# A graph network in one kernel: the last edge stage's one-hot product turned round, and the layers' node phase re-ordered

## The chip, the cores and the metric

The kernel runs on one core of a Trainium2 chip. Times are device microseconds (us) of that core; the metric is the time of one execution. Engines are named as in the profile: PE is TensorE (PEld its weight loads), DVE is VectorE, ACT is ScalarE, POOL is GpSimd, SP is SyncE.

## What is computed

Four graph blocks run in a row over the same graph of 3,125 nodes and 103,125 edges, sorted by target node; features are 64 float32 numbers per node. Only the last two matter here.

```python
# third block: five SAGE layers
xj = x[src]
amax  = segment_max(xj, dst);  amean = segment_sum(xj, dst) / max(deg, 1)
x = silu(layer_norm(concat([amax, amean]) @ wl.T + bl + x @ wr.T) + x)
...
# fourth block (the last edge stage and what follows it)
msg = relu(x[src] + edge_attr_10 @ W_edge + b_edge)
agg = segment_sum(msg, dst)
out = batch_norm(relu(relu((x + agg) @ W1 + b1) @ W2 + b2))
```

## The kernel before

**Edges.** The edges are padded to 128 x 810 and cut into 30 chunks of 27 tiles of 128 edges. Each chunk needs the source rows of its edges. They come in two ways. POOL fetches most tiles with one indirect gather each (`Gathers.gather`, L232: 128 rows of 64 numbers out of `h_rows`, two buffers). The others are "picked": node rows lie on chip as three bfloat16 parts that add up to the float32 value (`parts`), DVE makes one-hot matrices for 25 groups of 125 nodes (`make_hots`, L254, a ring of 10), and PE multiplies them.

In the five layers 10 tiles are picked and 17 gathered. `lift` (L282) has the parts as stationary operand (64 columns) and streams 320 columns of one-hots, in two sides that write PSUM partitions 0 to 63 and 64 to 127; all three parts add up in PSUM. DVE then copies the result (`hold_lifted`, L289), PE transposes it five times (`stand`, L297), and ACT brings it with the gathered rows into the scan's layout (L1130, L1132). DVE makes two scans along the edges (L1170, maximum and sum), ACT writes the results out (L1138, L1141) and a DMA stores them.

In the last edge stage 6 tiles are picked and 21 gathered. `pick` (L265) has a one-hot tile as stationary operand (128 columns) and streams the 192 columns of the parts; DVE adds the three parts up (`add_parts`, L1540). In the middle of each chunk's picks, after group 8, `edges()` makes the edge terms from `attr` (11 rows, float32): 6 products into the picks' banks (L1593) and 21 into `ps_edge` (L1596). It first waits until DVE's `message` (L1547) has used the edge terms of the chunk before. `message` waits for the gathers. ACT takes ReLU of each half of the features into the PSUM tile of the scan (L1507, L1510), and DVE scans each half (L1555).

DVE's order in a chunk of the last stage is written out by hand, and work on the next chunk's one-hots lies between:

```python
hots_of(i + 1, 1 - k, g_next, 0, 5)
add_parts(i, k, g)
hots_of(i + 1, 1 - k, g_next, 5, 10)
message(i, k, g)
hots_of(i + 1, 1 - k, g_next, 10, 14)
scan(i, 0)
hots_of(i + 1, 1 - k, g_next, 14, 19)
scan(i, 1)
hots_of(i + 1, 1 - k, g_next, 19, NA)
```

**Nodes of a layer.** After a layer's edges, POOL gathers each node's last scan row in 25 indirect gathers of 125 rows (L1233), in 7 groups of up to 4. Sums that cross a partition's end are carried: `fix.turn`, a short scan, `fix.turn_back`, then `fix.bring` (L332) multiplies the carries to the nodes, group by group. PE transposes the node rows `hl` first (L1328). Then for each group DVE adds the carried sum (L354), makes `big`, scales, takes the maximum (L358, L1271, L1273, L1274); PE transposes the group (L1328), brings the carries of two groups ahead, and makes the two products, with `w_agg` and `w_self` (L1349). DVE adds the bias (L1254) and normalises in two halves. ACT takes SiLU into `hl` (L1307), and DVE splits `hl` into the three parts with four operations on all 1,600 numbers of a partition (`split_rows`, L243 to L246). The last nodes phase has the same carry and gathers (L1643, L354).

## Time and profile before

| | us |
|---|---|
| median of 3 runs | 7017.13 (7015.34 to 7019.69) |
| the profiled execution, its own time | 7024.85 |
| its span in the trace | 7023.0 |
| five layers, first gather to the end of the last node phase | 2076 to 5981 |
| last edge stage | 6081 to 6899 |
| last nodes phase | 6899 to 7023 |
| busy in the span: PE / DVE / POOL / ACT | 4787.8 / 5188.1 / 4902.4 / 2625.4 |

No engine is busy all through. Each stage has its own limit, and a stage is read by the wait that ends last in it. The busy time of PE is modelled, and starts of instructions are safer than their ends.

### The profile page before, as it was taken

What the parts mean: (1) busy time and instruction counts of PE and PEld (TensorE: products, weight loads), DVE (VectorE), ACT (ScalarE), POOL (GpSimd) and SP (SyncE); (2) the same over time, 40 slices, a digit from 0 to 9 for tenths busy, and PEclk for the clock granted to TensorE, in tenths of its full rate; (3) what the DMA queues carried; (4) which work ended last, traced back from release to release, by engine and by line L of the source; (5) the groups of instructions that cost most, each with busy time, mean ns of one, the idle gap of its engine ahead of it and who ended that gap; (6) DMA issues with size and microseconds to landing.
All of it is one profiled execution on the core that took longest, in us unless ns stands there. A gap on an engine that the chain in (4) does not pass through costs nothing. (4 is left out here: it accounts for less than half of the span.)

```text
span 7023.0 us, 153375 instructions
## 1 busy us (share of the span) xinstructions
PE 4787.8 (68%) x58704; PEld 4063.1 (58%) x58704; DVE 5188.1 (74%) x10261; ACT 2625.4 (37%) x1616; POOL 4902.4 (70%) x4182
## 2 busy tenths in 40 slices
PE   5121112111159997899969998899969997588895
PEld 5121112111147776677757776677757776588884
DVE  8555555555159997899969997899969997666663
ACT  0122222211015554355535554455535554233231
POOL 4588888888617776677757776677757775277773
PEclk9555555555569999899979998899979997688875
DMA  5566666666413333233323333233323332122230
GB/s 236 100 102 105 93 93 102 104 94 94 62 37 111 121 121 105 78 119 111 121 62 121 120 119 98 86 111 121 119 64 121 119 111 93 33 77 76 77 80 26
DMA packets 439125, 691.07 MB, mean 98 GB/s; under 512 B 215328, under 2 KB 320828, under 8 KB 418008
## 3 DMA queue, kind: packets, MB, share of 16 engines
q0 software_dynamic: 231696, 178.11, 16.9%
q1 hardware_dynamic: 180948, 214.85, 11.6%
q10 hardware_dynamic: 26382, 296.81, 10.7%
q8 instruction: 59, 0.97, 0.1%
q14 instruction: 40, 0.33, 0.0%
HBM read 298.07 MB, written 391.20 MB: 98 GB/s over the span
## 5 line engine op out<-in xcount | busy, mean ns | idle before, releaser
L232 POOL DMA_INDIRECT sage_edges_got<-h_rows,all_index x2550 | 2633.7, 1033 | 1095.5 <-issue 1084.8
L282 PE MATMUL sage_edges_ps_feat<-sage_edges_hots,all_parts 125*64 125x320 bf16 x45000 | 3123.7, 300 | 141.8 <-DVE sage_edges_hots L254 141.3
L282 PEld LDWEIGHTS sage_edges_ps_feat<-sage_edges_hots,all_parts 125*64 125x64 bf16 x45000 | 2530.8, 110 | 711.9 <-DVE sage_edges_hots L254 192.0
L254 DVE TENSOR_SCALAR sage_edges_hots<-all_picked_src,all_node_id 125x1280 bf16<-125x1280 f16 x3750 | 1886.9, 566 | 132.3 <-PE sage_edges_ps_feat L282 71.4
L929 POOL DMA_INDIRECT table<-scatter_sums,scatter_to_row x810 | 1371.6, 1693 | 312.2 <-issue 191.9
L232 POOL DMA_INDIRECT last_edges_got<-h_rows,all_index x630 | 609.5, 967 | 325.8 <-issue 325.8
L883 PE MATMUL scatter_ps_pick<-all_curv_part,scatter_turned_hot 125*128 125x25 bf16 x2430 | 70.1, 182 | 1030.2 <-DVE scatter_turned_hot L782 1030.2
L1138 ACT ACTIVATE sage_edges_both<-sage_run_max 128x1728 f32<-128x1728 f32 x150 | 497.8, 3319 | 675.7 <-DVE sage_run_max L1170 662.6
L1141 ACT ACTIVATE sage_edges_both<-sage_run_sum 128x1728 f32<-128x1728 f32 x150 | 495.6, 3304 | 495.7 <-DVE sage_run_sum L1170 495.7
L883 PEld LDWEIGHTS scatter_ps_pick<-all_curv_part,scatter_turned_hot 125*128 125x128 bf16 x2430 | 67.1, 104 | 1035.8 <-DVE scatter_turned_hot L782 1035.8
L1170 DVE TENSOR_TENSOR_SCAN sage_run_sum<-sage_edges_mask_sum,sage_edges_ps_work 128x1792 f32<-128x1792 bf16 x150 | 582.9, 3886 | 5.1
L1170 DVE TENSOR_TENSOR_SCAN sage_run_max<-sage_edges_mask_max,sage_edges_ps_work 128x1792 f32<-128x1792 bf16 x150 | 582.9, 3886 | 5.2
L265 PE MATMUL last_edges_ps_pick<-all_parts,last_edges_hots 125*128 125x192 bf16 x4500 | 446.1, 268 | 71.6 <-DVE last_edges_msg L1540 44.6
L819 DVE TENSOR_TENSOR scatter_to_row<-all_src_f,scatter_diff 128x27 int32<-128x27 f32 x30 | 5.6, 187 | 648.4 <-POOLq L933 648.2
L265 PEld LDWEIGHTS last_edges_ps_pick<-all_parts,last_edges_hots 125*128 125x128 bf16 x4500 | 425.0, 108 | 89.4 <-issue 51.0
L898 PE MATMUL scatter_ps_sum<-scatter_rows,scatter_same 128*128 128x129 f32 x1620 | 252.3, 331 | 283.1 <-DVE scatter_rows L846 275.3
L898 PEld LDWEIGHTS scatter_ps_sum<-scatter_rows,scatter_same 128*128 128x128 f32 x1620 | 246.7, 245 | 286.0 <-issue 286.0
L751 ACT ACTIVATE scatter_gate<-scatter_gate 128x1728 f32<-128x1728 f32 x30 | 49.3, 1643 | 944.3 <-DVE scatter_gate L838 944.3
L254 DVE TENSOR_SCALAR last_edges_hots<-all_picked_src,all_node_id 125x768 bf16<-125x768 f16 x750 | 295.5, 432 | 144.3 <-PE last_edges_ps_pick L265 129.5
L1132 ACT ACTIVATE sage_edges_ps_work<-sage_edges_got 128x1088 f32<-128x1088 f32 x150 | 316.2, 2108 | 152.3 <-DMA sage_edges_got<-h_rows,all_index 152.3
L1125 ACT ACTIVATE sage_edges_mask_max<-all_keep_big 128x1792 bf16 (+1 forms) x150 | 254.7, 1698 | 108.5 <-ACT sage_edges_both L1141 108.4
L1233 POOL DMA_INDIRECT sage_agg<-scan_rows,all_end_row x125 | 157.0, 1256 | 163.0 <-POOLq L1103 100.2
(311 smaller groups left out, 4888.6 us busy)
## 6 DMA issues: line engine op xcount, KB each, us to landing
scan_rows<-sage_edges_both ACTq DMA_DIRECT2D x150, 1728.0 KB
all_picked_src<-by_tile SPq DMA_DIRECT2D x180, 320.0 KB
sage_edges_got<-h_rows,all_index POOLq DMA_INDIRECT x2550
first_rows<-prep_zero SPq DMA_DIRECT2D x30, 877.5 KB
scatter_filled<-first_rows SPq DMA_DIRECT2D x30, 877.5 KB, 16.3
scatter_tile_src<-by_tile SPq DMA_DIRECT2D x30, 864.0 KB
scatter_rows<-in_edge SPq DMA_DIRECT2D x30, 864.0 KB, 10.0
sum_rows<-last_edges_both ACTq DMA_DIRECT2D x30, 864.0 KB
```

The lines of the kernel that those rows point to most:

```text
L232: pool.indirect_dma_start(got[:, k, i, :], None, rows, bass.IndirectOffsetOnAxis(ap=index[:, k, i:i + 1], axis=0)).then_inc(self.gathered[ ...
L254: nc.vector.tensor_scalar(hots[:, (k * NA + a) % RING, :], tile_src[0:NB, k, PICKED - self.xt:PICKED, :].rearrange("b t e -> b (t e)"), no ...
L265: ins = nc.tensor.matmul(ps_pick[:, k % buffers, j // PAIR, j % PAIR * 3 * D:(j % PAIR + 1) * 3 * D], hots[:, (k * NA + a) % RING, j * P:( ...
L282: ins = nc.tensor.matmul(ps_feat[side * D:(side + 1) * D, q, 0:SPAN], parts[:, a, s, :], hots[:, (k * NA + a) % RING, at:at + SPAN], start ...
L898: ins = nc.tensor.matmul(ps_sum[:, j % 3, i * RW:(i + 1) * RW], same[:, k, j * GR + i, :], rows[:, k, j * GR + i, :], start=True, stop=True)
L929: pool.indirect_dma_start(tables[at % NT], bass.IndirectOffsetOnAxis(ap=to_row[:, k, i:i + 1], axis=0), sums[:, k, i, :], None, compute_op ...
L1125: nc.scalar.activation(mm3, bc(keep_big[:, bass.ds(i, 1), :], [P, D, W1]), ACT.Copy).then_inc(masks, 1)
L1132: nc.scalar.activation(in3[:, :, 1:1 + source_rows.tp], got[:, k, :, :].rearrange("p t f -> p f t"), ACT.Copy).then_inc(source_rows.used[k ...
L1138: nc.scalar.activation(both[:, :, 0:D].rearrange("p t f -> p f t"), max3[:, :, 1:W1], ACT.Copy).then_inc(rows_ready, 1)
L1141: nc.scalar.activation(both[:, :, D:2 * D].rearrange("p t f -> p f t"), sum3[:, :, 1:W1], ACT.Copy).then_inc(rows_ready, 1)
L1170: v.tensor_tensor_scan(out[:], mask[:], turned, 0.0, keeps, joins).then_inc(scanned, 1)
L1233: pool.indirect_dma_start(agg[:, a, :], None, scan_rows, bass.IndirectOffsetOnAxis(ap=end_row[:, a:a + 1], axis=0)).then_inc(ends_got[i], 16)
```

## The change

Four things are changed.

1. Last edge stage: 8 tiles are picked and 19 gathered. The one-hot product is turned round as in the layers (`lift_whole`: parts stationary, 512 columns of one-hots streamed, two sides in one PSUM bank). The edge terms of these 8 tiles are two products of 512 columns into the same bank; 19 products go to `ps_edge`. DVE copies the bank (`hold_whole`), PE transposes it four times (`stand_whole`), ACT takes ReLU of these tiles from PSUM in separate instructions. `msg` has only the 19 gathered tiles.
2. Layers, edges: the last group's products are ordered so that the first bank is ready early, and `hold_lifted` is two copies of half the size; `stand` starts with the first half.
3. Layers, nodes: ACT copies all brought carries to SBUF (`take`), PE makes all seven `bring` groups in a row ahead of the aggregate's work, the `w_self` products start each bank ahead of their turn (`begin`, after one zero product), DVE has four operations per group and one over all nodes ahead of them, and the first part of the split is a SiLU of ACT.
4. The node gathers (layers and last) fetch 128 rows, not 125; `end_row` has 128 rows.

```diff
-PICKED_LAST = 6
-PAIR = 2
+PICKED_LAST = 8
+SIDE_LAST = PICKED_LAST // 2
...
+    def lift_whole(self, pe, nc, ps_feat, hots, parts, c, k, middle):
+        pe.wait_ge(self.picked, c + 2)
+        for a in range(NA):
+            pe.wait_ge(self.hot_made, c * NA + (a + 1))
+            for s in range(3):
+                for side in range(2):
+                    at = side * SIDE_LAST * P
+                    ins = nc.tensor.matmul(ps_feat[side * D:(side + 1) * D, 0:SIDE_LAST * P], parts[:, a, s, :],
+                                           hots[:, (k * NA + a) % RING, at:at + SIDE_LAST * P],
+                                           start=(a == 0 and s == 0), stop=(a == NA - 1 and s == 2))
+            ins.then_inc(self.hot_used, 1)
+            if a == MIDDLE:
+                middle()
+    def hold_whole(self, dve, nc, ps_feat, feat, c):
+        dve.wait_ge(self.hot_used, c * NA + (NA + RING))
+        nc.vector.tensor_copy(feat[:], ps_feat[:, 0:SIDE_LAST * P]).then_inc(self.picked, 1)
+    def stand_whole(self, pe, nc, feat, ps_rows, ident, c):
+        pe.wait_ge(self.picked, c + 3)
+        pe.wait_ge(self.stood_read, c + 1)
+        for j in range(SIDE_LAST):
+            ins = nc.tensor.transpose(ps_rows[:, j * P:(j + 1) * P], feat[:, j * P:(j + 1) * P], ident[:])
+        ins.then_inc(self.stood, 1)
...
     def hold_lifted(self, dve, nc, ps_feat, feat, c):
+        dve.wait_ge(self.first_lifted, c + 1)
+        nc.vector.tensor_copy(feat[:, 0, :], ps_feat[:, 0, 0:SPAN]).then_inc(self.first_held, 1)
         dve.wait_ge(self.hot_used, c * NA + (NA + RING))
-        nc.vector.tensor_copy(feat[:], ps_feat[:, :, 0:SPAN]).then_inc(self.picked, 1)
+        nc.vector.tensor_copy(feat[:, 1, :], ps_feat[:, 1, 0:SPAN]).then_inc(self.picked, 1)
...
+    def take(self, act, nc, ps_carry, brought, i, L):
+        a0, n = pieces(NA, TG)[i]
+        act.wait_ge(self.brought, L * NGT + i + 1)
+        nc.scalar.activation(brought[:, a0:a0 + n, :], ps_carry[0:NB, i % 2, 0:n * P].rearrange("p (a f) -> p a f", f=P),
+                             ACT.Copy).then_inc(self.taken, 1)
...
-                                    pool.indirect_dma_start(agg[:, a, :], None, scan_rows,
+                                    pool.indirect_dma_start(agg_all[:, a, :], None, scan_rows,
...
+                            dve.wait_ge(fix.taken, L * NGT + NGT)
+                            link(v.tensor_tensor(brought[:, :, 0:D], brought[:, :, 0:D],
+                                                 bc(no_carry[:].unsqueeze(2), [NB, NA, D]), ALU.add))
...
                             fix.turn_back(pe, nc, ps_carry, carry_t, ident, L)
-                            for i in range(2):
+                            for i in range(NGT):
                                 fix.bring(pe, nc, ps_carry, carry, carry_from, i, L)
-                            for i, (a0, n) in enumerate(groups):
+                            pe.wait_ge(held_out, L * (2 * NGT) + NGT)
+                            begin(0)
+                            begin(1)
+                            for i, at in enumerate(groups):
                                 pe.wait_ge(agg_ready, L * (2 * NGT) + (2 * i + 2))
                                 pe.sem_inc(stepped, 1)
-                                turn(agg, NGT + i, (a0, n))
-                                if i + 2 < NGT:
-                                    fix.bring(pe, nc, ps_carry, carry, carry_from, i + 2, L)
+                                turn(agg, NGT + i, at)
+                                if 0 < i < NGT - 1:
+                                    pe.wait_ge(added, L * NGT + i)
+                                    begin(i + 1)
                                 pe.wait_ge(held_out, L * (2 * NGT) + (NGT + i + 1))
...
+                                multiply(agg_t, w_agg, i, True).then_inc(made, 1)
...
                             act.wait_ge(source_rows.used[k], g + (L * (NCH // 2) + 2))
-                            act.wait_ge(source_rows.picked, i + (L * NCH + 3))
-                            nc.scalar.activation(in3[:, :, 1:W1], msg[:, :, 0:DH].rearrange("p t f -> p f t"),
-                                                 ACT.Relu).then_inc(e_turned, 1)
+                            nc.scalar.activation(in3[:, :, 1:1 + source_rows.tp],
+                                                 msg[:, :, 0:DH].rearrange("p t f -> p f t"), ACT.Relu).then_inc(e_turned, 1)
+                            act.wait_ge(source_rows.stood, i + (L * NCH + 1))
+                            nc.scalar.activation(lifted_in, lifted_out[:, 0:DH, :, :], ACT.Relu).then_inc(e_turned, 1)
...
-                                    for j in range(source_rows.xt):
-                                        at = j % PAIR * 3 * D
-                                        nc.tensor.matmul(ps_pick[:, j // PAIR, at:at + D], attr[:, k, source_rows.tp + j, :],
-                                                         w_edge[:], start=False, stop=False, skip_group_check=True)
+                                    for side in range(2):
+                                        at = source_rows.tp + side * SIDE_LAST
+                                        nc.tensor.matmul(ps_feat[side * D:(side + 1) * D, 0:SIDE_LAST * P], w_edge[:],
+                                                         attr[:, k, at:at + SIDE_LAST, :].rearrange("k t e -> k (t e)"),
+                                                         start=False, stop=False)
```

`split(h)` in DVE's node phase does the last three operations of the old split on one half of the nodes, once ACT's SiLU has written the first part of that half.

## Rows read from the trace of the kernel before

**Rows 1.** Windows: the first layer's edges and the last edge stage.
```profile
core 0: us, PE busy (x) PEld busy (x) DVE busy (x) ACT busy (x) POOL busy (x), PEclk, DMA share, GB/s
2075.00:2765.00 690.00, 645.88 (x9150) 521.89 (x9150) 637.80 (x896) 374.09 (x179) 527.32 (x510) 0.99 0.36 113
...
6080.00:6900.00 820.00, 714.36 (x6120) 690.38 (x6120) 511.15 (x933) 250.56 (x150) 609.50 (x630) 0.80 0.29 74
```

**Rows 2.** Groups, last edge stage: busy us, mean ns, idle before and its releaser.
```profile
L232 POOL DMA_INDIRECT last_edges_got<-h_rows,all_index x630 | 609.5, 967 | 325.8 <-issue 325.8
...
L254 DVE TENSOR_SCALAR last_edges_hots<-all_picked_src,all_node_id 125x768 bf16<-125x768 f16 x750 | 295.5, 432 | 144.3 <-PE last_edges_ps_pick L265 129.5 <-issue 0.5
...
L1547 DVE TENSOR_TENSOR last_edges_msg<-last_edges_got,last_edges_ps_edge 128x1344 f32<-128x1344 f32 x30 | 46.6, 1553 | 77.1 <-DMA last_edges_got<-h_rows,all_index 77.0
```

**Rows 3.** Groups, the layers: the gathers, and ACT's wait for them.
```profile
L232 POOL DMA_INDIRECT sage_edges_got<-h_rows,all_index x2550 | 2633.7, 1033 | 1095.5 <-issue 1084.8 <-DMA all_picked_src<-by_tile 10.7
...
L1132 ACT ACTIVATE sage_edges_ps_work<-sage_edges_got 128x1088 f32<-128x1088 f32 x150 | 316.2, 2108 | 152.3 <-DMA sage_edges_got<-h_rows,all_index 152.3
```

**Rows 4.** Timeline of PE, one chunk of the last stage: start, us, what.
```profile
6427.14 4.63 PE L265 MATMUL last_edges_ps_pick<-all_parts,last_edges_hots 125*128 125x192 bf16 x54 [1.54 <-DVE last_edges_msg L1540]
6431.70 1.55 PE L1593 MATMUL last_edges_ps_pick<-last_edges_w_edge,all_attr 11*128 11x64 f32 x12
6433.09 5.76 PE L1596 MATMUL last_edges_ps_edge<-last_edges_w_edge,all_attr 11*128 11x64 f32 x42
6438.78 10.43 PE L265 MATMUL last_edges_ps_pick<-all_parts,last_edges_hots 125*128 125x192 bf16 x96
6450.74 4.63 PE L265 MATMUL last_edges_ps_pick<-all_parts,last_edges_hots 125*128 125x192 bf16 x54 [1.54 <-DVE last_edges_msg L1540]
```

**Rows 5.** Windows of one us in that chunk; PEclk is third from the end.
```profile
6436.00:6437.00 1.00, 1.00 (x11) 1.00 (x10) 1.00 (x4) 1.00 (x1) 0.69 (x2) 0.91 0.31 47
6437.00:6438.00 1.00, 1.00 (x6) 1.00 (x6) 0.96 (x4) 1.00 (x2) 0.70 (x2) 0.50 0.02 4
...
6443.00:6444.00 1.00, 1.00 (x10) 0.96 (x9) 0.46 (x2) 1.00 (x1) 0.70 (x1) 0.68 1.08 408
```

**Rows 6.** Timeline of PE and DVE, one chunk of a layer.
```profile
4008.18 0.77 PE L297 MATMUL sage_edges_ps_work<-all_ident,sage_edges_feat 128*128 128x128 f32 x5 [0.92 <-DVE sage_edges_feat L289]
4008.88 15.68 PE L282 MATMUL sage_edges_ps_feat<-sage_edges_hots,all_parts 125*64 125x320 bf16 x228
...
4007.30 0.82 DVE L289 COPY sage_edges_feat<-sage_edges_ps_feat 128x640 f32<-128x640 f32 x1 [0.42 <-PE sage_edges_ps_feat L282]
...
4017.36 2.44 DVE L254 TENSOR_SCALAR sage_edges_hots<-all_picked_src,all_node_id 125x1280 bf16<-125x1280 f16 x5
```

**Rows 7.** Timeline of the fifth layer's node phase: PE, then DVE.
```profile
5914.95 2.01 PE L332 MATMUL sage_nodes_ps_carry<-sage_carry,all_carry_from 128*125 128x128 f32 x16 [0.38 <-DVE sage_carry L346]
5920.05 0.62 PE L1328 MATMUL sage_nodes_ps_turn<-all_ident,sage_agg 125*128 125x125 f32 x4 [3.10 <-DVE sage_agg L1274]
...
5941.02 1.10 PE L1328 MATMUL sage_nodes_ps_turn<-all_ident,sage_agg 125*128 125x125 f32 x4
5941.91 1.91 PE L332 MATMUL sage_nodes_ps_carry<-sage_carry,all_carry_from 128*125 128x128 f32 x8
5943.61 0.52 PE L1349 MATMUL sage_nodes_ps_out<-sage_w_agg,sage_nodes_agg_t 128*125 128x64 f32 x2
...
5948.31 1.10 PE L1328 MATMUL sage_nodes_ps_turn<-all_ident,sage_agg 125*128 125x125 f32 x4
...
5917.65 0.42 DVE L354 TENSOR_TENSOR sage_agg<-sage_agg,sage_nodes_ps_carry 125x256 f32<-125x256 f32 x1 [2.76 <-DMA sage_agg<-scan_rows,all_end_row]
...
5961.84 0.42 DVE L1254 TENSOR_TENSOR sage_nodes_y<-sage_nodes_ps_out,sage_vecs 125x256 f32<-125x256 f32 x1 [2.66 <-PE sage_nodes_ps_out L1349]
...
5979.09 1.83 DVE L246 TENSOR_TENSOR all_parts<-sage_nodes_scratch,all_parts 125x1600 bf16<-125x1600 f32 x1
```

**Rows 8.** Sources of two gathers: duration ns min/median/max, first and last start.
```profile
L232 POOL DMA_INDIRECT last_edges_got<-h_rows,all_index x630: 940/947/1167, 6081.4 to 6881.7; - x158
...
L1643 POOL DMA_INDIRECT last_agg<-sum_rows,all_end_row x25: 1182/1195/1207, 6900.6 to 6936.5; - x25
```

More of the change, by code:

```diff
@@ new lines, in lift, with product @@
+    def lift(self, pe, nc, ps_feat, hots, parts, c, k):
+        pe.wait_ge(self.picked, c + 2)
+        def product(a, s, q, side):
+            at = (side * 2 + q) * SPAN
+            return nc.tensor.matmul(ps_feat[side * D:(side + 1) * D, q, 0:SPAN], parts[:, a, s, :],
+                                    hots[:, (k * NA + a) % RING, at:at + SPAN],
+                                    start=(a == 0 and s == 0), stop=(a == NA - 1 and s == 2))
+        for a in range(NA - 1):
+            pe.wait_ge(self.hot_made, c * NA + (a + 1))
+            for s in range(3):
@@ L279, in lift @@
                 for q in range(2):
                     for side in range(2):
-                        at = (side * 2 + q) * SPAN
-                        ins = nc.tensor.matmul(ps_feat[side * D:(side + 1) * D, q, 0:SPAN], parts[:, a, s, :],
-                                               hots[:, (k * NA + a) % RING, at:at + SPAN],
-                                               start=(a == 0 and s == 0), stop=(a == NA - 1 and s == 2))
+                        ins = product(a, s, q, side)
             ins.then_inc(self.hot_used, 1)
+        pe.wait_ge(self.hot_made, c * NA + NA)
@@ L301 @@
 class Carry:
-    READS = 2
     def __init__(self, sem, name, stepped):
@@ L1287, in _ @@
                             dve.wait_ge(added, L * NGT + NGT)
[L1288 removed]
+                            centre(halves[1])
                             norm.variance(nc, link, y[:], scratch[:], halves[1])
                             finish(1)
[L1292 to L1293 removed]
+                            for h in range(2):
+                                split(h)
                             dve.sem_inc(stepped, 1)
@@ L1315, in _ @@
                             norm.act(act, nc, L * 2 + 1, halves[1])
-                            for h in range(2):
-                                silu(h, halves[h])
+                            silu(hl)
+                            silu(parts[:, :, 0, :])
                             nc.scalar.activation(res[:], y[:], ACT.Silu).then_inc(silu_out, 1)
```

150 lines of the change are left out of this document (85 added, 65 removed).

## The prediction

> **What bounds the kernel now.** I read first the windows by stage, then the groups with their idle times, then the timelines of one chunk of the last stage, one chunk of a layer and one node phase. The reader is to see that three stages have three different limits.
>
> *The last edge stage is bound by POOL's gathers.* Its 630 gathers start from 6081.4 to 6881.7 [rows 8], one each 1.272 us: 0.967 busy and 0.305 between [rows 2]. A chunk of 21 takes 26.7 us. DVE's `message` waits for gathers, 77 us in all [rows 2]. PE has slack, though less than a trace at full clock would show: TensorE's granted clock is 0.80 of full over the stage, against 0.99 in a layer [rows 1]. In the chunk shown it falls to half 5.1 us after the small float32 products start (6431.70 to 6436.8) and returns 4.9 us after the picks resume: 6.8 us at half [rows 4, 5].
>
> *The layers' edges are bound by POOL too.* 17 gathers at 1.033 + 0.305 make 22.7 us a chunk; 690 us for 30 chunks is 23.0 with the ends [rows 1, 3]. ACT waits for gathers about 1.0 us a chunk (152 us over 150 chunks) [rows 3]. DVE (0.92 busy) and PE (0.94) are close behind, but behind [rows 1].
>
> *A node phase is bound by PE*, once the first nodes have arrived. A group takes it 7.29 us (5941.02 to 5948.31): 0.89 transposes, 1.70 the carries of a later group, 4.70 for eight products, 16 instructions of 0.29 [rows 7]. It goes from 5920.05 to the product behind the bias at 5961.84.
>
> **Last edge stage, step by step.** A float32 product stands as two instructions (42 for 21).
>
> POOL: two gathers less of 1.272 make 24.2 us a chunk, 2.5 less. If POOL stayed the bound, 30 chunks would give 76 us. So I add up the new PE chunk at full clock:
> - Transposes: five take 0.70 to the next product (4008.18 to 4008.88) [rows 6]; four, 0.58.
> - Lift: 228 products of 320 columns start within 15.4 us, 0.068 each, so two sides run side by side in 0.136: 320 columns at 2.4 GHz (133 ns) plus 3 ns. With 512 columns a pair takes 0.216; 75 pairs make 16.2. Before, 150 picks took about 12.4 (54 in 4.56) [rows 4].
> - Two edge terms of 512 columns: no row has this form. Twice 512 columns per instruction are 0.43 us; four in a row are 1.7, with two side by side 1.3. I take 1.5. They replace 12 small instructions (1.39) [rows 4].
> - 38 small instructions at 0.113 (33 at full clock between 6433.09 and 6436.8) [rows 4, 5]: 4.3.
> - The bubble: PE waits 0.92 for DVE's copy of 640 numbers, which takes 0.82 [rows 6]. 256 numbers take it 0.42 [rows 7], so a number costs 1.04 ns and 512 take 0.69; PE waits 0.79, and 0.16 for the last product's tail: 0.95.
>
> Sum: 0.58 + 16.2 + 1.5 + 4.3 + 0.95 = 23.5, just below POOL's 24.2. But the clock does not stay up. The small block is what it falls in, and the block stays, 4.3 us long instead of 5.7 plus 1.4. 6.8 us at half cost 3.4 us: 26.9. Because the block is shorter, some chunks should lose less; bounds are no loss (then POOL's 24.2) and 10 us at half (28.5). I take 6.0 us at half, 3.0 lost: **26.5 us**, with PE now the bound and the two gathers given back. Against 26.7 this is -0.2 over 29 chunks, -5; the first chunk, which starts at half clock and has more columns, ends some 3 us later. Net -2 us.
>
> Costed at nothing: DVE, 17.0 us busy a chunk [rows 1]. Its 25 one-hots are 0.39 now (295.5 / 750) [rows 2], at most 0.49 as in a layer [rows 6], +2.4; the copy is shorter than the reduction. 19.4 lies under 26. `message` now also waits for ACT's last ReLU of the chunk before; behind it stand one-hots of which PE holds up to ten. ACT, a third busy, takes more instructions for the same numbers. PE reaches `edges()` 6.5 us after DVE's copy, `message` is due after five one-hots and itself, about 4. If that cover is gone, PE idles the difference.
>
> On this stage the Trainium skill (TensorEngine Tiling, Key Properties) speaks against the change: changing the tiling mode, not just the tile, drains TensorE. The new chunk changes between 64-column sides and whole products about four times. The layer's transposes show one such place with 0.12 us per transpose and no further gap behind them [rows 6], and by that nothing is added; by the rule, at one 0.16 us tail for each, the chunk would be 0.6 us longer and the stage 19.
>
> **Layers, edges.** DVE copies the first bank while PE still works on the second; PE waits about 0.6 instead of 0.92 and has two transposes less to do behind it, 0.5 us in all. Inside a layer POOL hides this (ACT's 1.0 us wait): nothing. At a layer's end nothing hides it: 5 x 0.5 = 2.5 us gained. If the two copies delay DVE by their extra 0.1 to 0.2 us, the same wait covers it.
>
> **Layers, node phase** (times of [rows 7]). The seven `bring` groups now start at 5914.95 in a row: 16 instructions in 1.76, 0.88 a group, ending at 5920.6; ACT's copies follow each, the last ends at about 5921.1. Only then comes DVE's operation over all nodes, 1.84 like its neighbours of 1,600 numbers, to 5922.9, then the first group, 1.6. PE turns the first group at 5924.6, 4.6 *later* than now (5920.05). Until then it makes `begin(0)` and `begin(1)`. From there a group costs 0.89 + 0.2 (zero product) + 4.70 = 5.8 to 6.0 instead of 7.29, and the copy of ACT is hidden behind `begin`. Group 0 costs 3.4 to 4.0, groups 1 to 4 23.8, group 5, with a `begin` of one tile, 4.1. Product 5 is then ready at 5956.2, against 5961.7: 5.6 us earlier. Behind it DVE has one small operation of 0.2 less. The split: ACT makes the first part in two instructions while DVE waits 1.1 us longer, and DVE drops 1.84 - about even, -0.2. Per layer -5.8, five layers **-29**. Bounds: if PE ran its groups at full clock, -10 each; if ACT and DVE put the first group off by 3 us more, -3.
>
> **Gathers of 128 rows.** 125 rows take 1.195 us, 128 rows of the same width 0.947 [rows 8]. In a layer the gathers are hidden: group 0 arrives at 5917.65, DVE now comes at 5922.9. In the last nodes phase the chain ends in them: 25 x 0.25 = **-6**. If the difference has another cause, 0.
>
> **Sum.** -2 - 2.5 - 29 - 6 = -39.5. The profiled execution took 7024.85 (1.85 outside its span), 7.7 above the median of 7017.13; the difference is taken as the same: 7017.1 - 39.5 = about **6977 us**.
>
> **Rivals.**
> - *The clock stays up, or loses little.* For it: no layer chunk loses it, the new lift is denser, the block shorter. Against: the block is the same kind of work and longer than the pauses of a layer chunk. The period becomes 24.2 to 25.5, the stage gives 32 to 70, total 6947 to 6909.
> - *The new PE chunk is longer* (drains by the rule above, 1.7 for the large edge terms, 8 us at half). 27.3 to 28.3: stage +20 to +49, total 6999 to 7028, most of it within the measurement's reach of no change.
> - *Slower: each chunk keeps half clock for 10 us or more*, seldom leaving it before the next block. Price 28.5 - 26.5 = 2.0 x 29 = 58 us, total 7035. It decides from 28.4 us a chunk. Half clock for 10 us would have to follow a block that ends after 4 to 6 us; in the chunk shown 4.9 us of picks brought it back.
> - *The node phase gains nothing*, because the first group starts even later, or DVE's halves are the end of it: total 6977 + 29 = 7006.
>
> **How the numbers follow.** My case, 0.50: 6977, own range 6958 to 6998. Clock stays up 0.20; longer PE chunk 0.18; slower 0.06; node phase without gain 0.06. The range 6925 to 7010 leaves out the lower part of the clock case and the slower one. What a measurement can tell from no change is about 0.2%, 14 us. Faster by more: my case, the clock case and a third of the rest, 0.77; the same 0.15; slower 0.08.
>
> **What would show it.** After: starts of L232's successor in the last stage 1.27 apart only within a chunk, with a pause before each 19, and `message` no longer waiting for gathers; PE without idle but the bubble; granted clock of the stage still well below 0.99. Chunk of the layers unchanged at 22.7. Node phase: PE's first turn later by 4 to 5, its last earlier by 5 to 6. Last gathers at 0.95. I am wrong if the stage's clock is near 1 and its gathers never pause (too slow a forecast), or if a chunk exceeds 28.

## The result, and the profile after

The changed kernel takes 6911.45 us (median of 4 runs, 6904.10 to 6924.98) against 7017.58 of the kernel before, run beside it: a ratio of 0.9851, 95% interval [0.9834, 0.9868]. That is 106 us less, where 39.5 were forecast, and 6911 lies below the range of 6925 to 7010. A second measurement gave 0.9851 again, [0.9837, 0.9865]. The profiled execution took 6904.10. Of all executions behind this document one was slow, one of `three_halves` at 11,038 us, and that kernel's median below is of its five others.

By stage, in us, from the traces (before; after; after in the second measurement). A node phase runs from DVE's first instruction in it to the last written part of the features, the other stages from their first gather or from the end of the stage before; pauses of 1.8 us between layers are left out. The two profiled executions lie 121 us apart, more than the medians: the one before was 7 us above its median, the one after 7 us below.

| stage | before | after | again |
|---|---|---|---|
| five layers' edges | 3532.0 | 3503.2 | 3513.4 |
| five node phases | 365.1 | 308.0 | 307.8 |
| the dense stage after the layers | 100.5 | 92.7 | 92.4 |
| last edge stage | 819.1 | 800.6 | 800.6 |
| last nodes phase | 122.4 | 111.9 | 112.2 |

The dense stage's 8 us are no part of the change: of the variants below, some with all of the change's other parts show 100 us there, some 92.5, as a stretch near its start runs at half clock or at full clock. The last nodes phase varies in the same way, between 112 and 118. So some 8 to 14 us of a whole-kernel time are luck of the clock.

Windows of the changed kernel, a layer's edges and the last edge stage (as [rows 1]; PEclk is third from the end):

```profile
core 0: us, PE busy (x) PEld busy (x) DVE busy (x) ACT busy (x) POOL busy (x), PEclk, DMA share, GB/s
2080.00:2770.00 690.00, 650.28 (x9140) 527.29 (x9136) 640.59 (x926) 370.97 (x179) 521.79 (x509) 0.99 0.36 113
5990.00:6790.00 800.00, 759.47 (x5880) 433.89 (x5880) 528.94 (x933) 240.66 (x210) 569.30 (x570) 0.88 0.28 74
```

The clock of the last stage rose from 0.80 to 0.88, and PE is busy 95% of it. Its bound moved from POOL to PE: `message`, which waited 77 us for gathers before [rows 2], waits for nothing now.

```profile
L1616 DVE TENSOR_TENSOR last_edges_msg<-last_edges_got,last_edges_ps_edge 128x1216 f32<-128x1216 f32 x30 | 42.3, 1411 | 0.0
```

PE's timeline of one chunk there (start, us, what):

```profile
6309.44 0.66 PE L283 MATMUL last_edges_ps_rows<-all_ident,last_edges_feat 128*128 128x128 f32 x4 [0.79 <-DVE last_edges_feat L276]
6310.03 6.02 PE L267 MATMUL last_edges_ps_feat<-last_edges_hots,all_parts 125*64 125x512 bf16 x54
6315.98 1.07 PE L1663 MATMUL last_edges_ps_feat<-all_attr,last_edges_w_edge 11*64 11x512 f32 x4
6316.98 4.45 PE L1667 MATMUL last_edges_ps_edge<-last_edges_w_edge,all_attr 11*128 11x64 f32 x38
6321.36 12.24 PE L267 MATMUL last_edges_ps_feat<-last_edges_hots,all_parts 125*64 125x512 bf16 x96
6334.47 0.65 PE L283 MATMUL last_edges_ps_rows<-all_ident,last_edges_feat 128*128 128x128 f32 x4 [0.86 <-DVE last_edges_feat L276]
```

Read the starts: transposes 0.59, 54 lifts in 5.95, the large edge terms 1.00, 38 small ones 4.38, then 96 lifts up to the bubble of 0.86. Only these 96 take longer than at full clock (0.110 each, 10.6 us); their first microseconds are at half:

```profile
6321.00:6325.00 4.00, 4.00 (x22) 1.88 (x23) 0.97 (x2) 3.35 (x2) 3.09 (x4) 0.57 0.45 165
6325.00:6328.00 3.00, 3.00 (x30) 1.59 (x28) 2.42 (x5) 0.01 (x1) 2.09 (x4) 1.00 0.42 130
```

This chunk takes 25.0 us and has 3.4 us at half clock. It is of the milder kind. Most chunks, 17 of 29, take about 26.6 and have 6.8 us at half, as the next one, where the clock falls inside the block of small products:

```profile
6342.00 5.36 PE L1667 MATMUL last_edges_ps_edge<-last_edges_w_edge,all_attr 11*128 11x64 f32 x38
6347.28 12.94 PE L267 MATMUL last_edges_ps_feat<-last_edges_hots,all_parts 125*64 125x512 bf16 x96
...
6361.02 0.66 PE L283 MATMUL last_edges_ps_rows<-all_ident,last_edges_feat 128*128 128x128 f32 x4 [0.79 <-DVE last_edges_feat L276]
```

The period of 25.96 us, from one `message` to the next, is the mean of both kinds and one chunk of 28.1. A chunk has 5.6 us at half clock on average and loses 2.8 by it; without that either kind would take 23.2.

The layers' gathers and ACT's wait for them, changed kernel (as [rows 3]: busy, mean ns, idle before):

```profile
L233 POOL DMA_INDIRECT sage_edges_got<-h_rows,all_index x2550 | 2606.3, 1022 | 1073.5 <-issue 1068.9 <-DMA all_picked_src<-by_tile 4.6
L1159 ACT ACTIVATE sage_edges_ps_work<-sage_edges_got 128x1088 f32<-128x1088 f32 x150 | 315.8, 2105 | 150.7 <-DMA sage_edges_got<-h_rows,all_index 150.7
```

A gather takes 1.022 instead of 1.033; 2,550 of them are 27 us, nearly the whole of the 29 that the layers' edges gained in this trace. The fifth layer's node phase, PE (as [rows 7]; DVE began it at 5835.85, against 5907.88 before):

```profile
5852.74 0.62 PE L1378 MATMUL sage_nodes_ps_turn<-all_ident,sage_agg 125*128 125x125 f32 x4 [2.05 <-DVE sage_agg L1322]
...
5855.77 1.04 PE L1378 MATMUL sage_nodes_ps_turn<-all_ident,sage_agg 125*128 125x125 f32 x4
5856.61 0.42 PE L1392 MATMUL sage_nodes_ps_out<-all_zero_h 125*125 125x256 bf16 x1
5856.96 1.94 PE L1385 MATMUL sage_nodes_ps_out<-sage_w_self,sage_nodes_self_t 64*125 64x64 f32 x8
5858.83 1.94 PE L1385 MATMUL sage_nodes_ps_out<-sage_w_agg,sage_nodes_agg_t 128*125 128x64 f32 x8
5860.56 1.04 PE L1378 MATMUL sage_nodes_ps_turn<-all_ident,sage_agg 125*128 125x125 f32 x4
...
5878.92 0.42 DVE L1281 TENSOR_TENSOR sage_nodes_y<-sage_nodes_ps_out,sage_vecs 125x256 f32<-125x256 f32 x1
```

PE's first turn comes 16.9 us after DVE's beginning, against 12.2 before: 4.7 later. A group then takes 4.79 (5855.77 to 5860.56) instead of 7.29, and product 5's bias comes at 43.1 instead of 54.0.

### The profile page after: what moved, and what is told of

Its sections match the earlier page's. It is cut to its first block and busy times, and to the rows that moved or that the text cites. A ratio compares the mean times of both kernels' runs of the same rounds, so it can differ in the third digit from the quotient of the medians.

```text
span 6902.3 us, 153535 instructions
## 1 busy us (share of the span) xinstructions
PE 4811.3 (70%) x58499; PEld 3803.7 (55%) x58499; DVE 5186.9 (75%) x10382; ACT 2626.7 (38%) x1721; POOL 4803.3 (70%) x4122
## 3 DMA queue, kind: packets, MB, share of 16 engines
q0 software_dynamic: 223376, 176.19, 17.3%
q10 hardware_dynamic: 26382, 296.81, 10.6%
## 5 line engine op out<-in xcount | busy, mean ns | idle before, releaser
L233 POOL DMA_INDIRECT sage_edges_got<-h_rows,all_index x2550 | 2606.3, 1022 | 1073.5 <-issue 1068.9
L291 PEld LDWEIGHTS sage_edges_ps_feat<-sage_edges_hots,all_parts 125*64 125x64 bf16 x45000 | 2567.9, 110 | 727.7 <-DVE sage_edges_hots L255 267.5
L233 POOL DMA_INDIRECT last_edges_got<-h_rows,all_index x570 | 569.6, 999 | 316.5 <-issue 287.8
L267 PE MATMUL last_edges_ps_feat<-last_edges_hots,all_parts 125*64 125x512 bf16 x4500 | 563.4, 415 | 27.1 <-DVE last_edges_hots L255 27.1
L255 DVE TENSOR_SCALAR last_edges_hots<-all_picked_src,all_node_id 125x1024 bf16<-125x1024 f16 x750 | 340.6, 491 | 173.8 <-PE last_edges_ps_feat L267 166.1
L267 PEld LDWEIGHTS last_edges_ps_feat<-last_edges_hots,all_parts 125*64 125x64 bf16 x4500 | 268.4, 119 | 301.5 <-issue 65.5
L1154 ACT ACTIVATE sage_edges_mask_sum<-all_keep 128x1792 bf16 (+1 forms) x150 | 252.2, 1681 | 0.0
```

The source lines that it names most:

```text
L233: pool.indirect_dma_start(got[:, k, i, :], None, rows, bass.IndirectOffsetOnAxis(ap=index[:, k, i:i + 1], axis=0)).then_inc(self.gathered[ ...
L255: nc.vector.tensor_scalar(hots[:, (k * NA + a) % RING, :], tile_src[0:NB, k, PICKED - self.xt:PICKED, :].rearrange("b t e -> b (t e)"), no ...
L267: ins = nc.tensor.matmul(ps_feat[side * D:(side + 1) * D, 0:SIDE_LAST * P], parts[:, a, s, :], hots[:, (k * NA + a) % RING, at:at + SIDE_L ...
L291: return nc.tensor.matmul(ps_feat[side * D:(side + 1) * D, q, 0:SPAN], parts[:, a, s, :], hots[:, (k * NA + a) % RING, at:at + SPAN], star ...
L1154: nc.scalar.activation(ms3, bc(keep[:, bass.ds(i, 1), :], [P, D, W1]), ACT.Copy).then_inc(masks, 1)
```

## Experiments

Fifteen kernels ran, each in 5 rounds beside the kernel before. `after_again` is the changed kernel once more. Each other is the changed kernel with one thing altered, but for `three_halves` and `four_halves`, where two are. The kernel before took 7017 to 7023 us beside them, so the ratios compare better than the times.

### One part undone at a time

`old_last` has the old last edge stage, `old_nodes` the old node phase (with gathers of 128 rows), `no_split` the old lift, one copy and the old stand in the layers, `rows125` gathers of 125 rows.

```diff
 no_split
-        nc.vector.tensor_copy(feat[:, 0, :], ps_feat[:, 0, 0:SPAN]).then_inc(self.first_held, 1)
-        nc.vector.tensor_copy(feat[:, 1, :], ps_feat[:, 1, 0:SPAN]).then_inc(self.picked, 1)
+        nc.vector.tensor_copy(feat[:], ps_feat[:, :, 0:SPAN]).then_inc(self.picked, 1)
 rows125
-    pool.indirect_dma_start(agg_all[:, a, :], None, scan_rows, ... end_row[:, a:a + 1]
+    pool.indirect_dma_start(agg[:, a, :], None, scan_rows, ... end_row[0:NB, a:a + 1]
 old_last: PICKED_LAST = 6, pick, add_parts, edges() and ReLU as before
 old_nodes: Carry and the layers' node phase as before
```

> The changed kernel with the last edge stage as before (6 picked tiles, one-hots stationary). Theory: the last stage gave 18.6 us in the two traces, so about 6911 + 18 = 6930, and only that stage differs. Rival: the two-part copy, which sits in the layers, and the node phase need nothing of it, but the stage's gain is the clock's luck of one execution; then 6911 within 8.

> The changed kernel with the layers' node phase (and the last nodes' carry) as before, gathers of 128 rows kept. Theory: five node phases gave 57 us in the traces, most of it from the order on PE, a few from the faster gathers; so 6911 + 50 = 6961, layers' edges unchanged. Rival 1: only the 29 us that the forecast gave the order, the rest is gathers: 6940. Rival 2: the edges' 29 us come with the node phase too: 6990.

> The changed kernel with one copy of 640 numbers and the old order of the last group in the layers. Theory: the copy in two parts is what shortened a layer's edges (gathers of 1.022 instead of 1.033 us mean, and 0.65 at the end), so +29, 6940. Rival, as forecast: POOL hides it but for 2.5 us, the shorter gathers have another cause: 6914.

> The changed kernel with node gathers of 125 rows. Theory: hidden in the layers, on the path in the last nodes phase, +6, to +10 with what the two traces show there: 6917 to 6921, that gather at 1.19 us again. Rival: the layers' node phases wait for it too, 5 x 5 us more: 6945.

| kernel | us | ratio [95%] | what it changed in its trace |
|---|---|---|---|
| old_last | 6935.37 | 0.9879 [0.9863, 0.9896] | last stage 817.2 |
| old_nodes | 6944.83 | 0.9896 [0.9879, 0.9912] | node phases 335.7 |
| no_split | 6932.21 | 0.9873 [0.9857, 0.9890] | layers' edges 3530.7 |
| rows125 | 6930.01 | 0.9872 [0.9856, 0.9889] | node phases 326.3, last nodes 123.2 |

Against 6911.45 the four cost 24, 33, 21 and 19 us: 97 of the 106. These totals hold the clock's luck too (the dense stage took 100 us in `old_last`, `old_nodes` and `no_split`), and the intervals of `no_split` and `rows125` overlap that of the changed kernel. The stages are firmer: 16.6 us, 27.7, 27.5 (17.3 against the second measurement), and 18.3 in the node phases plus 11.3 in the last nodes phase. Each part pays, each in its own stage. Two of them pay where I had written nothing: the two-part copy, and the 128-row gathers inside the layers. Of my expectations `old_last` came out; `old_nodes` landed near its first rival (6940), not at 6961; `no_split` cost 8 us less than expected; `rows125` fell between theory and rival. Groups of `rows125`, with the wait that the changed kernel does not have:

```profile
L1260 POOL DMA_INDIRECT sage_agg<-scan_rows,all_end_row x125 | 164.2, 1313 | 159.0 <-POOLq L1130 97.9 <-issue 61.1
L1315 DVE TENSOR_TENSOR sage_agg<-sage_agg,sage_nodes_brought 125x256 f32<-125x256 f32 (+1 forms) x35 | 13.8, 396 | 54.1 <-DMA sage_agg<-scan_rows,all_end_row 53.5
```

Four gathers of 1.20 + 0.305 are 6.0 us a group. In `rows125` PE's turns of groups 4 and 5 follow at 6.2 and 6.3 us, where the changed kernel has 4.8 and 5.1: PE waits for the gathers. But 128 rows help the old order too (`old_nodes`: 335.7 for the phases, 365.1 with 125 rows). There the first group arrives 1.6 us earlier and so the first turn comes at 10.7 instead of 12.3, and PE runs some groups at full clock.

### The node phase: grouping the products

`alternate` puts the two products of a tile one behind the other as before the change, `own_behind` puts the `w_self` products as a block behind the `w_agg` block. Both leave only the zero product ahead, and have the same instructions.

```diff
 in begin(i)
-    multiply(self_t, w_self, i, False)
 own_behind
-    multiply(agg_t, w_agg, i, True).then_inc(made, 1)
+    multiply(agg_t, w_agg, i, False)
+    multiply(self_t, w_self, i, True).then_inc(made, 1)
 alternate: the same products, tile by tile, agg_t then self_t
```

> The changed kernel, but in the layers' node phase the two products of a tile stand one behind the other (last scan row's weight, then own weight, tile by tile, as in the kernel before), both behind the group's transposes; only the zero product is made ahead. Theory: a product costs more when its neighbour has another number of rows (128 and 64): 0.29 us an instruction alternated, 0.22 to 0.23 in a block of one kind. A group then takes PE about 5.9 us in place of 4.8: over some 5.5 groups 6 us a layer, and 3.5 us a layer more because groups 0 and 1 have nothing made ahead: node phases +9 us each, total about 6955 us. Rival: the spacing goes by the clock alone and grouping is worth nothing; then this kernel equals the one with the two blocks behind the transposes (own_behind): about +3.5 us a layer, 6928 us.

> The changed kernel, but the products with the own weight stand as a block behind the block of the other weight, both behind the group's transposes; only the zero product is made ahead. It differs from alternate in the order of the same instructions alone. Theory: a group costs 4.8 us as in the changed kernel, and only groups 0 and 1 lose what was made ahead while PE waited: 3.5 us a layer, +18 us, total about 6928 us, 27 us less than alternate. Rival: what was gained came from making the own products ahead, not from the blocks: then it is as slow as alternate, 6945 to 6955 us.

Measured: `alternate` 6985.67, 0.9957 [0.9944, 0.9971], node phases 374.8; `own_behind` 6946.98, 0.9903 [0.9887, 0.9919], node phases 342.7. PE in `alternate`, one tile pair and the group:

```profile
5906.87 1.10 PE L1378 MATMUL sage_nodes_ps_turn<-all_ident,sage_agg 125*128 125x125 f32 x4
...
5908.65 0.68 PE L1416 MATMUL sage_nodes_ps_out<-sage_w_agg,sage_nodes_agg_t 128*125 128x64 f32 x2 [0.46 <-ACT sage_nodes_agg_t L1349]
5909.25 0.68 PE L1416 MATMUL sage_nodes_ps_out<-sage_w_self,sage_nodes_self_t 64*125 64x64 f32 x2
5909.86 0.68 PE L1416 MATMUL sage_nodes_ps_out<-sage_w_agg,sage_nodes_agg_t 128*125 128x64 f32 x2
...
5913.51 1.10 PE L1378 MATMUL sage_nodes_ps_turn<-all_ident,sage_agg 125*128 125x125 f32 x4
```

and in `own_behind`:

```profile
5891.01 1.09 PE L1378 MATMUL sage_nodes_ps_turn<-all_ident,sage_agg 125*128 125x125 f32 x4
...
5892.78 1.94 PE L1385 MATMUL sage_nodes_ps_out<-sage_w_agg,sage_nodes_agg_t 128*125 128x64 f32 x8 [0.46 <-ACT sage_nodes_agg_t L1349]
5894.65 1.94 PE L1385 MATMUL sage_nodes_ps_out<-sage_w_self,sage_nodes_self_t 64*125 64x64 f32 x8
5896.52 1.09 PE L1378 MATMUL sage_nodes_ps_turn<-all_ident,sage_agg 125*128 125x125 f32 x4
```

Both at half clock (granted clock 0.50). Alternated, two instructions take 0.61; in a block eight take 1.87. By the single starts, an instruction inside a block follows 0.21 us after the one before it, whether that is of the same product or of the next; behind a change between 128 and 64 rows one takes 0.34 and the next 0.26. A change costs PE 0.19 us here. `alternate` has eight changes a group, `own_behind` two: six make 1.13 us.

A group takes 6.64, 5.51 and (changed kernel) 4.79: 1.13 for the grouping, all of it the changes, and 0.72 for having the own products ahead, where they hide ACT's copy (0.46 is PE's wait for it, the rest slower starts behind the wait). The theory on grouping holds (6.4 us a layer, 6 expected), and the rival of `alternate` is refuted. What was too small is the price of standing behind (6.9 us a layer, not 3.5), because the 0.72 comes in every group. So `own_behind` took the 6947 us of its rival, but not for its reason: it is far from as slow as `alternate`.

That agrees in kind with the Trainium skill (TensorEngine Tiling, Key Properties): a change of tiling mode, not just of tile, drains TensorE. Here it is 0.19 us each time.

### The last stage: six tiles, or eight

> The changed kernel with 6 tiles picked and 21 gathered in the last stage, the product still turned round (sides of 384 columns). Theory: POOL's 21 gathers are the bound again at 26.6 to 26.7 us a chunk, PE has slack: last stage +0.7 x 29 = 20 us, total about 6932 us, as for the kernel with the old stage: the turned form alone gives nothing, the two gathers fewer give all of it. Rival: the shorter PE chunk also keeps the clock up and gathers take 0.97: 26.7 all the same; if message waits less for PE than before, not more than 3 us of difference to the old stage (6932 to 6935 us).

`six` (only `PICKED_LAST = 6`) took 6948.94, 0.9902 [0.9888, 0.9917]: last stage 818.3, period 26.70, which is 21 x (0.967 + 0.305). With the old form it was 817.2. The turned product alone gives nothing; the two gathers less give the 18 us. (6948.94 is more than forecast because the layers' edges took 3520 in it, the upper end of what all variants showed, and the dense stage 100.)

### The last stage: where the small products stand

`spread` lays the 19 small products one or so behind each group from 8 to 24; `two_blocks` and `three_blocks` make two (behind groups 8, 16) or three blocks (8, 13, 18).

```diff
-            if a == MIDDLE:
-                middle()
+            if a in BLOCKS:
+                middle(BLOCKS.index(a))
...
-                                    for j in range(source_rows.tp):
+                                    for j in SPREAD[n]:
```

> The changed kernel, with the 19 float32 edge products of a chunk laid one or so behind each group from 8 to 24, in place of all 19 in a row after group 8; nothing else differs. Theory: the half-clock stretches of the last stage follow the block of small float32 products; without the block the granted clock stays near 1, PE needs about 23.5 us a chunk and POOL's 19 gathers (0.97 to 1.00 + 0.305 each, 24.2 to 24.8 us) are the bound. Against 25.96 us that is 1.2 to 1.8 us a chunk, 35 to 50 us in all: 6861 to 6877 us. Rival: each move between the two-sided products and the small ones costs PE a pause of its own (some 0.16 us, the tail of a product); 34 moves in place of 4 add about 5 us a chunk, more than the clock gives back: period 27 to 28, total 6940 to 6980 us.

> The changed kernel, with the 19 small float32 products of a chunk in two blocks (9 behind group 8, 10 behind group 16) in place of one. The spread form showed a granted clock of 0.99 in the stage, but about 0.12 us more at each change between the two kinds of product, 27 of them more than needed. Theory: a block of half the length no longer brings the clock down, and one block more costs two changes, 0.24 us: PE needs 23.4 us a chunk, POOL's gathers are the bound at 24.3 to 24.8; against 25.96 that is 34 to 48 us less than the changed kernel, ratio to the kernel before about 0.979. Rival: the clock falls behind each block, whatever its length; then a chunk has twice the time at half clock and takes 27 to 29 us, 30 to 90 us more than the changed kernel, ratio 0.989 to 0.998.

> The changed kernel, with the 19 small products in three blocks (6, 6 and 7, behind groups 8, 13 and 18). Theory: clock near 1 as in the spread form, four changes of kind more than one block, 0.5 us: PE 23.6 us a chunk, still under POOL's 24.3 to 24.8: ratio about 0.979, as two_blocks, and if two blocks still bring the clock down now and then, this one is the faster. Rival: a change of kind costs more where the block is short, and the end of ps_edge now comes later (group 18), so message and with it POOL's next gathers come later: period above 25.5, ratio 0.984 or more.

| kernel | us | ratio [95%] | clock | period |
|---|---|---|---|---|
| changed | 6911.45 | 0.9851 [0.9834, 0.9868] | 0.88 | 25.96 |
| spread | 6946.04 | 0.9902 [0.9887, 0.9918] | 0.99 | 26.64 |
| two_blocks | 6938.29 | 0.9874 [0.9859, 0.9890] | 0.88 | 26.48 |
| three_blocks | 6904.86 | 0.9831 [0.9817, 0.9844] | 0.96 | 25.35 |

`spread`, PE (the whole last stage has clock 0.99):

```profile
6309.83 0.84 PE L269 MATMUL last_edges_ps_feat<-last_edges_hots,all_parts 125*64 125x512 bf16 x6
6310.60 0.43 PE L1670 MATMUL last_edges_ps_edge<-last_edges_w_edge,all_attr 11*128 11x64 f32 x2
6310.96 0.84 PE L269 MATMUL last_edges_ps_feat<-last_edges_hots,all_parts 125*64 125x512 bf16 x6
```

Theory and rival were both half right. Without the block the clock does stay up. But six lifts and two small products take 1.13 (6309.83 to 6310.96), against 6 x 0.110 + 2 x 0.113 = 0.89 inside blocks: 0.12 for each change of kind. Sixteen pairs of changes more than in the one-block form are 3.9 us a chunk, and a chunk without half clock would be 23.2: together 27.1, measured 26.64, which makes it 0.11 a change over the whole stage. The rival had the total right (6940 to 6980), with a period of 27 to 28 a little too long. Two blocks did not keep the clock up (0.88 as before; 23 of 29 chunks had 6.8 us at half, against 17) and added their changes, 0.24 us: the rival was right in kind, its size too large. Three did, mostly. Their 25.35 was still not the 24.3 to 24.8 of the theory:

```profile
L236 POOL DMA_INDIRECT last_edges_got<-h_rows,all_index x570 | 589.8, 1035 | 292.1 <-issue 292.1
L1619 DVE TENSOR_TENSOR last_edges_msg<-last_edges_got,last_edges_ps_edge 128x1216 f32<-128x1216 f32 x30 | 42.6, 1420 | 100.0 <-DMA last_edges_got<-h_rows,all_index 100.0
```

POOL waits for nothing but its own issue here, and `message` waits for gathers again: POOL is the bound, at 19 x (1.035 + 0.305) = 25.5. The gather itself has become longer (0.967 in the kernel before, 1.00 in the changed one).

### What stretches a gather

The one-hot operations grew from 768 to 1,024 columns in the last stage; in the layers they have 1,280. Set against DVE's instructions, gathers of the layers before the change took 0.946 us where a one-hot operation ran beside them for less than a twentieth of the time (893 of 2,550), and 1.101 where one did for over nine tenths of the time (817). Two experiments: `half_hots` makes only 640 of the 1,280 columns in the layers, so the picked rows of five tiles are wrong; `three_halves` is `three_blocks` with each one-hot tile of the last stage made by two operations of 512 columns, complete; `four_halves` has four blocks.

```diff
-            nc.vector.tensor_scalar(hots[:, (k * NA + a) % RING, :], tile_src[...], node_id[:, a:a + 1], ...)
+            for j in range(0, self.xt, n):
+                ins = nc.vector.tensor_scalar(hots[:, (k * NA + a) % RING, j * P:(j + n) * P], ...)
```

> The changed kernel, with work left out in the layers: DVE makes each one-hot tile for 5 of the 10 picked tiles only, and PE streams those for both sides, so that the layers' picked rows are wrong for the other five; the numbers of products, gathers and copies are unchanged. Theory: a gather of POOL takes 0.945 us by itself and about 1.10 while DVE makes a one-hot; 53 of 100 us of gathers lie under one-hots. With one-hots of half the length that is about 28 of 100: mean 1.022 to about 0.985, 2,550 gathers: the layers' edges are 80 to 95 us shorter, ratio about 0.972. Rival: the long gathers come from something else (the queue, the transfers, the address pattern): their mean stays at 1.02 to 1.03 and the layers' edges move by less than 15 us.

> The kernel with three blocks of small products, and in the last stage each one-hot tile made by two DVE operations of 512 columns in place of one of 1,024; all results are complete. Theory: the gathers are stretched by long one-hot operations alone; with operations of 512 columns (about 0.26 us each, 3 us more DVE work a chunk, 21 of 24 us) a gather takes 0.95 in place of 1.035, so POOL's 19 take 23.9 us in place of 25.4; PE, at a clock of 0.95, needs about 24.5 and is the bound: last stage 20 to 30 us shorter than with three blocks, 0.979 to 0.980 of the kernel before. Rival: the share of time in which DVE makes one-hots stretches them; it grows, so the gathers stay at 1.03 or more and the period at 25.4 or above: 0.983 or more.

> As three_halves, with four blocks of small products (4, 5, 5, 5 behind groups 8, 12, 16 and 20). Theory: shorter blocks keep the clock at 0.98 or 0.99; two more changes of kind cost 0.24 us, PE needs 23.8: period 24.0 to 24.3, 7 to 12 us less than three_halves, ratio 0.978. Rival: the gathers are the bound at 25.4 whatever PE does (0.983), or the added changes cost more than the clock gives (then 0.1 to 0.3 us a chunk more than three_halves).

> The changed kernel once more, unaltered, as the mark for the others on this chip. Expected: 0.9845 to 0.9855 of the kernel before, its last stage's period 25.85 to 25.96 us, gathers 1.00 us there and 1.022 to 1.025 in the layers.

`half_hots`: 6788.16, 0.9667 [0.9654, 0.9681]; layers' edges 3379.1, 124 less. `three_halves`: 6859.73, 0.9769 [0.9756, 0.9782], last stage 738.6. `four_halves`: 6863.33, 0.9774 [0.9761, 0.9786], 740.4. `after_again`: 6916.53, 0.9851, its period 25.96 again. The groups of `half_hots` (layers), then of `three_halves` (last stage):

```profile
L233 POOL DMA_INDIRECT sage_edges_got<-h_rows,all_index x2550 | 2421.3, 950 | 1079.6 <-issue 1062.8 <-DMA all_picked_src<-by_tile 16.8
L256 DVE TENSOR_SCALAR sage_edges_hots<-all_picked_src,all_node_id 125x640 bf16<-125x640 f16 x3750 | 1301.3, 404 | 280.4 <-PE sage_edges_ps_feat L292 203.8 <-issue 35.4 <-DVE sage_run_sum L1198 6.8
```

```profile
L236 POOL DMA_INDIRECT last_edges_got<-h_rows,all_index x570 | 541.7, 950 | 301.7 <-issue 298.9 <-DMA all_picked_src<-by_tile 2.7
L260 DVE TENSOR_SCALAR last_edges_hots<-all_picked_src,all_node_id 125x512 bf16<-125x512 f16 x1500 | 463.9, 382 | 15.6 <-PE last_edges_ps_feat L274 8.3
```

What counts is the form of one operation, not the share of time. In `half_hots` 555 gathers lay for over nine tenths of their time under one-hots of 640 columns, and took 0.956. In `three_halves` DVE makes one-hots for longer than before (464 us against 321 with three blocks), and the gathers fell from 1.035 to 0.950: the rival is refuted. The period is 23.82, POOL's 19 x (0.950 + 0.305) = 23.85. That is 42 us less for the stage than with three blocks, where 20 to 30 were expected: I had taken PE for the bound at a clock of 0.95, but between the first and the last `message` the clock was 0.995 (0.97 with three blocks). `four_halves` brought nothing more, since POOL is the bound. These two beat both kernels, by 2.3% and 0.8%. My figure for `half_hots` (80 to 95 us) was too small, because I had scaled the share under one-hots and kept the stretch. The gathers themselves gave 0.073 x 2,550 = 185 us; the stage gave only 124, and its one-hots now wait 204 us for PE, against 57 in the changed kernel.

But the stretch does not simply grow with the length. Gathers under one-hots for over nine tenths of their time took 0.957 with 512 columns (`three_halves`), 0.956 with 640, 1.02 with 768 (the last stage before), 1.21 with 1,024 (the changed kernel, 67 gathers; 1.23 in `three_blocks`) and 1.10 with 1,280. Shown is that shorter operations help. Why 1,024 columns stretch a gather more than 1,280 stays open.

The Trainium skill (SBUF — State Buffer, Who interferes with whom) says that VectorE's two-port modes and GpSimd contend for a shared pair of ports, and that the later one blocks fully. The traces agree that VectorE's work stretches a gather; that the ports are the reason no run here shows. They do not bear out a full block: a gather beside the longest one-hots, which start every 0.46 us, loses 0.155 us, beside those of 1,024 columns (every 0.39 us) 0.27, and beside 640 columns hardly 0.01.

### Early first half, or two copies?

```diff
         dve.wait_ge(self.first_lifted, c + 1)
-        nc.vector.tensor_copy(feat[:, 0, :], ps_feat[:, 0, 0:SPAN]).then_inc(self.first_held, 1)
         dve.wait_ge(self.hot_used, c * NA + (NA + RING))
+        nc.vector.tensor_copy(feat[:, 0, :], ps_feat[:, 0, 0:SPAN]).then_inc(self.first_held, 1)
```

> The changed kernel, but in the layers DVE makes both copies behind the last product, one after the other; their number and size and the order of the products are those of the changed kernel. Theory: the gain of the two-part copy comes from the first half being early: PE's pause at the end of a chunk is shorter, and DVE's one-hots fall otherwise against the gathers; with both copies late the layers' edges are back at 3,525 to 3,535 us, ratio about 0.988, as for the kernel with the old copy (0.9873). Rival: the number of copies alone shifts the one-hots; the layers' edges stay at 3,500 to 3,510, ratio 0.985.

`late_copy` took 6910.43, 0.9844 [0.9830, 0.9857]; layers' edges 3512.1, gathers 1.025. That is the changed kernel (3503 and 3513): the rival holds, the early first half gives nothing. The gain sits in the first five gathers of a chunk, 5.45 us before and 5.48 with the old copy, but 5.27 in the changed kernel and 5.26 with late copies: 0.18 x 150 chunks = 27 us. Over the fourteen traces with two copies and full one-hots the layers' edges were 3500.6 to 3520.2, over the two without them 3530.7 and 3532.0. Which of DVE's instructions had to shift for it, and whether it is the second copy or PE's transposes starting after half a copy, was not tried and stays open.

## Why the prediction was wrong, by its steps

The forecast was -39.5. The order of the node phase, the bound of the last stage and the clock there worked as described, but four terms were too small, two of them because a gain was put at nothing for a reason that failed. Every error went the same way.

- **Node phase, -29 forecast, -57 measured: the group's size.** PE's first turn 4.6 later: 4.7 measured. But "a group costs 5.8 to 6.0" kept 0.29 an instruction from alternated products [rows 7] for products that now stand in blocks. They take 0.22 to 0.23, a group 4.8. Groups 1 to 4 took 19.4 us, not 23.8, and the bias of product 5 came 10.9 earlier than before, not 5.6: 5.3 x 5 layers = 27 of the 28 us missed. The sign stood in the rows: the `bring` instructions, with 128 columns, take 0.21 each, and the products with 64 columns 0.29 [rows 7]. The old node phase was paying 0.19 for a change eight times a group, one pair of instructions starting every 0.61 us as in `alternate`; I had counted changes of kind in the new last stage alone. The bound of -50 did not reach far enough either.
- **Gathers of 128 rows, -6 forecast.** In the last nodes phase they gave it (1.192 to 0.944, x 25 = 6.2). "In a layer the gathers are hidden" failed: I compared the arrival of group 0 alone, not the pace, 6.0 us a group with 125 rows against PE's new 4.8. `rows125` prices this at 18 us over five layers: without the faster gathers 18 of the 57 could not have been had. (The two misses are not to be added.)
- **Layers' edges, -2.5 forecast, -19 to -29 measured: "inside a layer POOL hides this".** POOL was the bound, as said; the step that failed is taking its 1.033 a gather as fixed. A gather depends on what DVE does beside it, and with two copies the first five gathers of a chunk are 0.18 us shorter. Which of DVE's instructions does it is open.
- **Last edge stage, -2 forecast, -18.5 measured: period 26.5 against 25.96.** PE was the bound and the clock fell behind the small block, as forecast. The large edge terms took 1.00, not 1.5 (0.5 of the 0.54). The lifts took 16.5, not 16.2. A chunk had 5.6 us at half clock and lost 2.8, near the 6.0 and 3.0 assumed. (Before it was 10.5 at half: the chunk that I read, with 6.8 [rows 4, 5], was one of the mild ones.) "Nothing is added" for the changes of kind was wrong: each costs about 0.12, as `spread` shows. The few of this stage were covered by the terms that came out smaller. (A slip without effect on the sum: 54 picks in 4.56 us make 12.7 for 150, not 12.4.)
- **The rival "clock stays up"** named 6947 to 6909, and the total fell into it, but not in that way: the period was 25.96, above its 24.2 to 25.5.
- **POOL's 24.2 us as the floor** was also off, though it did not decide: with one-hots of 1,024 columns it is 24.8 in the changed kernel and 25.5 in `three_blocks`, with 512 it is 23.8.
- **Luck.** The dense stage's 8 us and some 4 of the last nodes phase's 10 are the clock's, and were no part of the forecast.
- **The range** summed the last stage's uncertainty and little else. The node phases' bound of -50 stood in the text and not in the range.

## What to carry to other kernels

Keep matrix products of one shape together: going back and forth cost 0.12 us a change at full clock and 0.19 at half, about as much as one instruction. The exception here was a block in which the clock fell: three blocks beat one (780.2 us for the stage, not 800.6), 17 did not. When two engines overlap, a duration in the trace is that of the present overlap: price a change also by what it moves beside the engine that bounds, and try shorter operations of its neighbour. When one stage of a pipeline becomes faster, compare the paces of all others with the new pace, group by group.

## What was not expected of the hardware

- A gather of 128 rows took 0.945 us by itself, 1.10 beside DVE operations of 1,280 columns (one every 0.46 us), 1.21 beside those of 1,024 (0.39), 0.956 beside those of 640 (0.30).
- The granted clock of the last stage was 0.88 with 38 small instructions in one block or in two, 0.96 with three, 0.99 with them spread out.
- A change between small float32 and two-sided products cost 0.12 us at 2.4 GHz, one between products of 128 and 64 rows 0.19 at 1.2 GHz.
